# Dense products of a graph network as three fp16 products, on one Trainium2 core

## The chip, the cores and the metric

The kernel runs on one core of a Trainium2 chip, in one launch. The metric is the device time in microseconds (us), the median of several runs. The core has TensorE (PE, matrix products; its weight loads are listed as PEld), VectorE (DVE), ScalarE (ACT), GpSimd (POOL) and SyncE (SP, which here only issues DMAs). All work from the on-chip memory SBUF; PE writes its sums to PSUM banks.

## The reference

Two layers over a graph of 1250 nodes with 512 features and 21250 edges with 128 features. `_mlp` is a product, layernorm, ReLU and a second product.

```python
xn = _layernorm(x, axis=-1)
x = x + _L0_gnn_ref(xn, ...) + _L0_mix_ref(xn[None], ...)[0]        # graph attention, linear attention
x = x + _L0_ffn_ref(_layernorm(x, axis=-1)[None], ...)[0]           # experts
xn = _layernorm(x, axis=-1)
x = x + _L1_gnn_ref(xn, edge_attr_128, ...) + _L1_mix_ref(xn[None], ...)[0]
x = x + _L1_ffn_ref(_layernorm(x, axis=-1)[None], ...)[0]

def _L0_ffn_ref(x, Wg, W, V, W2):                                   # 8 experts of 64, the best 2 per node
    topv, topi = jax.lax.top_k(jnp.einsum('bsd,de->bse', x, Wg), 2)
    w = jax.nn.softmax(topv, axis=-1)
    gw = jnp.sum(w[..., None] * jax.nn.one_hot(topi, E, dtype=x.dtype), axis=-2)
    for e in range(n_experts):
        h = jax.nn.silu(jnp.einsum('bsd,df->bsf', x, W[e])) * jnp.einsum('bsd,df->bsf', x, V[e])
        y = y + gw[..., e:e + 1] * jnp.einsum('bsf,fd->bsd', h, W2[e])

def _L1_gnn_ref(h, edge_feat, edge_index, ...):
    kv_in = jnp.concatenate([h[src], edge_feat], axis=-1)
    k, v, q = _mlp(kv_in, hk_...), _mlp(kv_in, hv_...), _mlp(h, hq_...)
    logits = jnp.sum(q[dst] * k, axis=-1) / np.float32(np.sqrt(HEAD))
    # softmax of the logits over the edges of each node, out = weighted sum of v
    out = _mlp(jnp.concatenate([out, h], axis=-1), no_...)
    return out + h

def _L1_mix_ref(x, W_qkv, W_proj, b_proj):                          # q, k, v = x W; out = q (k^T v) / (q sum k)
    q_, k_ = jax.nn.relu(q) + scale, jax.nn.relu(k) + scale

def _L1_ffn_ref(x, Wr, W1, b1, W2, b2):                             # 8 experts take 128 nodes each
    vals, idx = jax.lax.top_k(jax.nn.softmax(x_flat @ Wr, axis=0).T, 128)
    h = jax.nn.gelu(jnp.einsum('ecd,edf->ecf', x_flat[idx], W1) + b1[:, None, :], approximate=False)
    output = zeros.at[idx].add(vals[..., None] * (jnp.einsum('ecf,efd->ecd', h, W2) + b2[:, None, :]))
```

## The kernel before

The nodes are ten tiles of 125 (`P`, `T`), the 512 features four blocks of 128 (`KC`). The program is a row of blocks with a barrier between them; within one, each engine has its own list of instructions, written out by hand in program order, and waits on semaphores. An engine never passes an instruction that waits.

The first block (0 to 417 us) holds the layernorm, linear attention and graph attention of the first layer. Its last part normalises each node tile, PE flips it (four transposes, L398) and ACT copies it to `xnT`, features on the partitions. The same class `Layernorm` does this after every layer: `moments`, `normalise`, `flip`, `copy`.

`experts` (call 0): the router, ten tiles with 8 columns (L1097); DVE ranks the logits to gates. The first layer runs feature block by feature block: 20 units of 128 features x 250 nodes, each with the products of both matrices (L1114), SiLU by ACT (L1077) and a multiplication by DVE (L1049). Then 20 units more bring the gates onto the hidden values: a product with the selector `sel` spreads a gate over 64 partitions (L1129) and DVE multiplies (L1057). Only then come the ten second-layer products (L1135). In DVE's gaps the next block's weights have their column means taken off (`centre_ahead`).

`node_tables` (568 to 742 us): three products per node tile (L1377) for the node's part of keys, values and queries; keys and values go through a ring of four rows (`trow`) to memory by SP's queue (L1280), behind the loads of three second-layer matrices (L1264). The queries go through the class `NodeMlp`: `act`, `dve` and `pe` first flip all ten tiles with ReLU (L1194, L1175), and then make all ten second products (L1201). DVE also splits the edge weights to fp16 (`edge_weights`, L1296).

`edge_pass` twice (742 to 2133 us): 170 chunks of 125 edges each, gathered from the tables. These products are already three fp16 products with high and low parts. Neither pass changes.

`linear_attention` (2133 to 2318 us): keys and values per node tile (L544), queries per 128 features x 250 nodes (L589), then the small products and the output.

`node_output` (2318 to 2495 us): the node's half of the first product (L2018), repair of the sums of nodes whose edges cross chunks (one-hot matrices `oOT`, `oOH`, L2030, L2036, L2042), the other half (L2050), and `NodeMlp` again (L1194, L1201), whose output goes into the last layernorm.

`experts` (call 1, from 2495 us): router, first layer with Gelu (L1089), and beside it DVE picks for each expert the 128 largest of 1250 gates by 16 rounds of max and replace (L1039, L1040); then gates by `sel` (L1129, L1057) and second layer with the bias rows (L1135, L1138).

## Time and profile before

| | |
|---|---|
| median of 3 runs | 2635.74 us (2634.83 to 2637.76) |
| profiled execution, its own time | 2637.04 us |
| its span, first to last instruction | 2635.3 us |
| PE busy | 2478.0 us, 94% |
| weight loads | 1545.0 us, 59% |
| DVE busy | 1842.6 us, 70% |
| ACT busy | 1370.3 us, 52% |
| POOL busy | 1111.3 us, 42% |
| mean granted clock of PE | 0.947 |

Busy times of the engines overlap. A matmul of fp32 operands stands in the trace as two instructions, so a product of four blocks has eight. The duration of one matmul holds its way through the array; the price of a row of them is read from start to start.

### The profile page before, as it was taken

To read this page: it belongs to the slowest core of one execution; us is meant where nothing else is said; L and a number is where in the kernel's file an instruction comes from. 1 tells how busy PE (TensorE), PEld (TensorE's weight loads), DVE (VectorE), ACT (ScalarE), POOL (GpSimd) and SP (SyncE) were. 2 spreads that over 40 slices of the span, in tenths; PEclk is the share of its full clock that TensorE was granted. 3 is DMA by queue.
4 is the path that set the end of the run, shared out by engine and by line. 5 is a ranking of instruction groups with operands and counts; after the bars stand their busy time and mean duration, and the time that the engine had idled before them with its cause. 6 is when DMAs were issued, how large, how long until landed. Compare 5 with 4: busy or idle time off the path is not lost. (4 is left out here: it accounts for less than half of the span.)

```text
span 2635.3 us, 38733 instructions
## 1 busy us (share of the span) xinstructions
PE 2478.0 (94%) x10706; PEld 1545.0 (59%) x10706; DVE 1842.6 (70%) x4402; ACT 1370.3 (52%) x3790; POOL 1111.3 (42%) x887
## 2 busy tenths in 40 slices
PE   5999899999879999999997999999999989999869
PEld 3564347744346666666664666666666646554453
DVE  6473653342569999999997999999999932335581
ACT  1110311110258888888887888888888810002310
POOL 6777320000056666666654666666666510010000
PEclk9998898899889999999998999999999999889888
DMA  8000122032055555555545554444444420050001
GB/s 243 2 2 1 37 66 76 1 69 78 22 139 159 160 157 160 160 161 158 158 126 128 113 113 100 96 96 94 96 95 97 81 64 0 0 79 1 0 1 39
DMA packets 281703, 225.90 MB, mean 86 GB/s; under 512 B 181860, under 2 KB 225634, under 8 KB 281623
## 3 DMA queue, kind: packets, MB, share of 16 engines
q0 software_dynamic: 157760, 135.99, 20.4%
q1 hardware_dynamic: 121800, 82.53, 13.9%
q10 hardware_dynamic: 2063, 6.40, 0.8%
q8 instruction: 38, 0.62, 0.1%
q14 instruction: 42, 0.34, 0.1%
HBM read 203.63 MB, written 62.11 MB: 101 GB/s over the span
## 5 line engine op out<-in xcount | busy, mean ns | idle before, releaser
L1771 PE MATMUL pey<-W2Ev,erT 128*125 128x512 f16 x2040 | 468.9, 379 | 0.0
L1771 PE MATMUL pey<-W2Ek,erT 128*125 128x512 f16 x2040 | 468.7, 379 | 0.0
L1502 POOL DMA_INDIRECT hg<-hidden_k,srci x170 | 213.3, 1255 | 436.1 <-POOLq L1259 382.4
L1771 PEld LDWEIGHTS pey<-W2Ek,erT 128*125 128x125 f16 x2040 | 273.3, 136 | 136.2 <-issue 0.6
L1771 PEld LDWEIGHTS pey<-W2Ev,erT 128*125 128x125 f16 x2040 | 273.1, 136 | 135.9 <-issue 0.4
L1502 POOL DMA_INDIRECT hg<-hidden_v,srci x170 | 209.6, 1233 | 241.2 <-DVE ehs L1531 226.6
L1531 DVE TENSOR_TENSOR ehs<-peh,hg 125x512 f32<-125x512 f32 x340 | 235.2, 692 | 83.5 <-PE peh L1753 75.3
L1683 ACT ACTIVATE esq<-ehs 125x512 f32<-125x512 f32 x340 | 214.2, 630 | 139.9 <-DVE ehs L1531 139.9
L1509 POOL DMA_INDIRECT eqg<-queries,dsti x170 | 206.0, 1212 | 161.4 <-DVE logits L1574 160.2
L1515 POOL DMA_INDIRECT aggregate<-etot,scati x170 | 232.3, 1366 | 69.6 <-issue 51.7
L1694 ACT ACTIVATE er<-pet,edge_bek,edge_gk 128x125 f32<-128x125 f32 x680 | 250.8, 447 | 0.3 <-PE pet L1761 0.3
L1694 ACT ACTIVATE er<-pet,edge_bev,edge_gv 128x125 f32<-128x125 f32 x680 | 250.9, 447 | 0.0
L199 POOL DMA_INDIRECT counts<-cnum,cidx x170 | 205.0, 1206 | 66.0 <-issue 51.5
L1542 DVE TENSOR_TENSOR erT<-er,erT 128x500 f16<-128x500 f32 x340 | 227.6, 670 | 0.0
L1700 ACT ACTIVATE erT<-er 128x500 f16<-128x500 f32 x340 | 211.0, 620 | 10.8
L1554 DVE TENSOR_SCALAR exh<-ehs,ers 125x512 f32<-125x512 f32 x340 | 208.0, 612 | 0.6
L1761 PE MATMUL pet<-ident,exh 125*128 125x125 f32 x1360 | 204.1, 272 | 0.0
L1761 PEld LDWEIGHTS pet<-ident,exh 125*128 125x128 f32 x1360 | 171.1, 142 | 53.6 <-issue 2.4
L1678 ACT ACTIVATE efT<-ef 128x125 f16<-128x125 f32 x340 | 102.4, 301 | 51.8 <-DMA ef<-in_edge_attr 51.8
L1616 DVE SCALAR_TENSOR_TENSOR ewv<-pey,logits 125x512 f32<-125x512 f32 x170 | 114.3, 672 | 3.1 <-PE pey L1771 3.0
L1562 DVE TENSOR_TENSOR eprod<-pey,eqg 125x512 f32<-125x512 f32 x170 | 114.3, 672 | 2.5 <-PE pey L1771 2.5
L1569 DVE TENSOR_REDUCE ered<-eprod 125x16 f32<-125x512 f32 x170 | 115.4, 679 | 0.1
(387 smaller groups left out, 4169.0 us busy)
## 6 DMA issues: line engine op xcount, KB each, us to landing
ef<-in_edge_attr SPq DMA_DIRECT2D x340, 64.0 KB, 4.4
edr<-in_dst SPq DMA_DIRECT2D x170, 61.0 KB
counts<-shared ACTq DMA_DIRECT2D x1, 3750.0 KB, 13.8
aggregate<-shared SPq DMA_DIRECT2D x1, 2937.0 KB, 21.7
shared<-counts SPq DMA_DIRECT2D x10, 273.4 KB
counts<-cnum,cidx POOLq DMA_INDIRECT x170, 2.6
hg<-hidden_k,srci POOLq DMA_INDIRECT x170, 5.7
eqg<-queries,dsti POOLq DMA_INDIRECT x170, 5.5
```

The lines of the kernel that those rows point to most:

```text
L199: g.indirect_dma_start(out=self.cnt[:, :], out_offset=bass.IndirectOffsetOnAxis(ap=self.cidx[:, c:c + 1], axis=0), in_=self.cnum16[:, c:c ...
L1502: g.indirect_dma_start(out=hg[:, u % RB, :], out_offset=None, in_=tab[mode][:, :], in_offset=bass.IndirectOffsetOnAxis(ap=env.srci[:, c:c ...
L1509: g.indirect_dma_start(out=qg[:, x % RB, :], out_offset=None, in_=tab["q"][:, :], in_offset=bass.IndirectOffsetOnAxis(ap=env.dsti[:, x:x + ...
L1515: g.indirect_dma_start(out=agg[:, :], out_offset=bass.IndirectOffsetOnAxis(ap=env.scati[:, x:x + 1], axis=0), in_=tot[:, x % RB, :], in_of ...
L1531: dve.tensor_tensor(hs[:, u % 2, :], pe_h[u % 2][0:P, :], hg[:, u % RB, :], ALU.add).then_inc(f["hs"], 1)
L1542: dve.tensor_tensor(rT[:, u % RB, 1, :], r32[:, u % RB, :], rT[:, u % RB, 0, :], ALU.subtract).then_inc(f["r_lo"], 1)
L1554: dve.tensor_scalar(xh[:, u % 2, :], hs[:, u % 2, :], rs[:, u:u + 1], None, ALU.mult).then_inc(f["xh"], 1)
L1683: act.activation(sq[:, :], hs[:, u % 2, :], ACT.Square, accum_out=ssq[:, u:u + 1]).then_inc(f["sq"], 1)
L1694: last = act.activation(r32[:, u % RB, sl(k)], pt[u % 2][:, sl(k)], ACT.Relu, scale=G[:, k:k + 1], bias=BE[:, k:k + 1])
L1700: act.activation(rT[:, u % RB, 0, :], r32[:, u % RB, :], ACT.Copy).then_inc(f["r_hi"], 1)
L1761: last = pe.transpose(pt[u % 2][:, sl(k)], xh[:, u % 2, sl(k, 128)], env.ident[0:P, 0:P])
L1771: last = pe.matmul(py[u % 2][0:P, :], rT[:, u % RB, r, sl(k)], W2[:, w2, k, :], start=(k == 0 and r == w2), stop=(k == KC - 1 and r == 1))
```

## The change

Behind the graph attention every dense product of node features is made of three fp16 products. Operand a is kept as a high part (rounded to fp16) and a low part (a minus the high part, in fp16); high x high, high x low and low x high are summed in PSUM. Weights are scaled by 64 (`UP`) so that their low parts stay in range, and the scale is taken off when PSUM is read. ACT writes the high part (`high`), DVE the low part (`low`), and the weights' halves overwrite the fp32 weights from one block further ahead (`gap`), so a split of block k waits for that of block k - gap. Six things change with it:

- the last steps of `Layernorm` give both parts (`copy`, `low`);
- the first experts go node tile by node tile: products with 512 hidden columns, SiLU, the multiplication, then the gates as factors of rows (a node has one gate per expert), a flip, and the second product; the pass with `sel` is gone;
- `NodeMlp` joins flips and second products in one loop (`squares`, `relu`, `normalise`, `low`, `flip`, `product`);
- the last experts are node by node too, biases as rows in fp16;
- one-hot matrices and what they sum in `node_output` are fp16;
- weights of the coming block are split inside the block before, where they are loaded by then.

```diff
+TERMS = ((0, 0), (0, 1), (1, 0))
+
+def product3(pe, to, left, right, blocks, last=True):
+    for k in range(blocks):
+        for a, b in TERMS:
+            ins = pe.matmul(to, left(a, k), right(b, k), start=(k == 0 and a == b), stop=(last and k == blocks - 1 and a == 1))
+    return ins
+
+class Halves:
+    def high(self, act, k):
+        if k >= self.gap:
+            act.wait_ge(self.lo, k - self.gap + 1)
+        act.activation(self.half[:, k, 0, :], self.full[:, k, :], ACT.Copy, scale=self.scale).then_inc(self.hi, 1)
+
+    def low(self, dve, k):
+        dve.wait_ge(self.hi, k + 1)
+        dve.scalar_tensor_tensor(self.half[:, k, 1, :], self.full[:, k, :], self.scale, self.half[:, k, 0, :], ALU.mult, ALU.subtract)\
+           .then_inc(self.lo, 1)
...
 class Layernorm:
+    def low(self, dve, t):
+        dve.wait_ge(self.s["xn_hi"], self.b - T + t + 1)
+        hi, lo = (self.env.xn16[:, r, :, sl(t)] for r in range(2))
+        dve.tensor_tensor(lo, self.flipped(t), hi, ALU.subtract).then_inc(self.s["xnT"], 1)
...
 linear attention, call 1
+        if self.split:
+            act.wait_ge(s["mix_kv_weights"], 16 * 3)
+            for k in range(KC):
+                for n in "kv":
+                    self.split[n].high(act, k)
...
+        if split:
+            pe.wait_ge(split["k"].lo, KC)
...
 first_experts, VectorE
+                for t in range(T + 10):
+                    if 5 <= t < T + 5:
+                        i = t - 5
+                        dve.wait_ge(f["hT_hi"], i + 1)
+                        dve.tensor_tensor(hT[:, i % SLOTS, 1, :], pt[:, 0:KC * P], hT[:, i % SLOTS, 0, :], ALU.subtract).then_inc(f["hT"], 1)
+                    if 9 <= t < T + 9:
+                        ln.low(dve, t - 9)
+                    if t < T:
+                        dve.wait_ge(f["act"], t + 1)
+                        dve.wait_ge(f["v_ps"], t + 1)
+                        dve.tensor_tensor(h[:, t, :], pv[t % 2][0:P, :], ab[:, t % 2, :], ALU.mult).then_inc(f["h"], 1)
...
+                    for i in {1: (0,), 3: (1,), 5: (2,), 6: (3, 4, 5)}.get(t, ()):
+                        centre_ahead(dve, ahead, i)
...
 first_experts, TensorE
+                for t in range(T + 8):
+                    if t < T:
+                        left = lambda r, k: xn16[:, r, k, sl(t)]
+                        if t >= 2:
+                            pe.wait_ge(f["act"], t - 1)
+                        product3(pe, pa[t % 2][0:P, :], left, W1.part(), KC).then_inc(f["a_ps"], 1)
+                        if t >= 2:
+                            pe.wait_ge(f["h"], t - 1)
+                        product3(pe, pv[t % 2][0:P, :], left, WV.part(), KC).then_inc(f["v_ps"], 1)
...
 node_tables, VectorE
+                for i in range(T + 3):
+                    if i < T:
+                        mlp.normalise(dve, i)
+                    if 1 <= i <= T:
+                        mlp.low(dve, i - 1)
...
 node_output, TensorE
-                    for h in range(2):
-                        last = pe.matmul(pp[t % 2][0:P, :], OH[:, t, h, :], H[:, h, 0:D], start=(h == 0), stop=(h == 1))
+                    for i in range(4):
+                        last = pe.matmul(pp[t % 2][0:P, :], OH[:, t, i // 2, :], H16[:, i % 2, i // 2, 0:D], start=(i == 0), stop=(i == 3))
...
 node_output, VectorE, second MLP
+                for t in range(T + 4):
+                    if t < T:
+                        mlp.normalise(dve, t)
+                    if 1 <= t <= T:
+                        mlp.low(dve, t - 1)
+                    if 1 <= t <= 2 * KC:
+                        (ahead.W1 if t <= KC else ahead.W2).low(dve, (t - 1) % KC)
+                    if t >= 6:
+                        ln.low(dve, t - 6)
...
 last_experts, VectorE, behind the pick
+                    if t < T:
+                        dve.wait_ge(f["h"], t + 1)
+                        dve.tensor_tensor(by_expert(h[:, t, :]), by_expert(h[:, t, :]), gate[:, t, :].unsqueeze(2).to_broadcast([P, NE, D // NE]),
+                                          ALU.mult).then_inc(f["hs"], 1)
```

TensorE in the first experts, before. `pg` are router and gate products, `pa` the first layer, `py` the second, `fln` the flips of the layernorm.

```order
L1097 MATMUL pg_1<-WR_w,xnT 125x8 x40
L1114 MATMUL pa_1<-xnT,shared 128x250 x160
L1121 MATMUL pg_1<-ident,L 8x125 x10
L1129 MATMUL pg_1<-gwT,sel 128x250 x20
L1135 MATMUL py_1<-shared,h 125x512 x12
L398 MATMUL fln_1<-ident,XN 128x125 x4
L1135 MATMUL py_1<-shared,h 125x512 x4
```

The same engine and place now, the last node tile of the first layer and the first step behind it; `pa` and `pv` are the products with the two matrices, `pt` the flips of the hidden values.

```order
L145 MATMUL pa_1<-shared,xnT 125x512 x12
L145 MATMUL pv_1<-shared,xnT 125x512 x12
L1240 MATMUL pt_1<-ident,h 128x125 x4
L145 MATMUL py_1<-shared,hTe 125x512 x12
L456 MATMUL fln_1<-ident,XN 128x125 x4
L1240 MATMUL pt_1<-ident,h 128x125 x4
L145 MATMUL py_1<-shared,hTe 125x512 x12
```

The second product of a tile moved from behind all first products to a place five tiles behind its own first products; the last five stand after them.

VectorE in the second MLP of `node_output`, one tile, before (`opy` is the product in PSUM, `obv` a buffer).

```order
L1974 TENSOR_TENSOR obv<-opy_6,oB_w 125x512
L1976 TENSOR_TENSOR X<-X,obv 125x512
L362 BN_STATS ln_st_6<-X 125x6
L364 BN_AGGR ln_mv_6<-ln_st_6 125x2
L366 TENSOR_SCALAR ln_sd_6<-ln_mv_6 125x1
L371 RECIPROCAL ln_rs_6<-ln_sd_6 125x1
L373 TENSOR_SCALAR XN<-X,ln_mv_6,ln_rs_6 125x512
```

And now, one tile of the middle; `W_w` are weights of the last experts, `oaT` and `xnT` hold both parts.

```order
L1432 TENSOR_SCALAR XN<-XN,ors 125x512
L1437 TENSOR_TENSOR oaT<-osq,oaT 128x4x125
L165 SCALAR_TENSOR_TENSOR W_w<-W_w 128x512
L441 TENSOR_TENSOR xnT<-opa_6,xnT 128x4x125
L2276 SCALAR_TENSOR_TENSOR X<-opy_6,X 125x512
L410 BN_STATS ln_st_6<-X 125x6
L412 BN_AGGR ln_mv_6<-ln_st_6 125x2
L414 TENSOR_SCALAR ln_sd_6<-ln_mv_6 125x1
L419 RECIPROCAL ln_rs_6<-ln_sd_6 125x1
L421 TENSOR_SCALAR XN<-X,ln_mv_6,ln_rs_6 125x512
```

The normalisation of the MLP came into the loop, three subtractions were added, and one of two additions is gone (its bias is added to X by POOL beforehand).

## Rows read from the trace of the kernel before

**Rows 1.** Stages: length, busy us of PE, PEld, DVE, ACT, POOL, then clock, DMA

```profile
417.20:568.50 151.30, 145.77 (x570) 108.64 (x571) 63.52 (x142) 20.03 (x47) 0.00 (x0) 0.86 0.09 33
568.50:742.00 173.50, 152.70 (x360) 68.47 (x360) 70.53 (x122) 21.50 (x61) 0.77 (x1) 0.91 0.28 71
742.00:2133.00 1391.00, 1358.47 (x7184) 919.02 (x7184) 1256.44 (x2983) 1202.25 (x3432) 860.39 (x680) 0.98 0.51 125
2133.00:2317.90 184.90, 180.00 (x572) 103.27 (x572) 57.42 (x103) 9.16 (x18) 0.00 (x0) 0.93 0.07 22
2317.90:2494.60 176.70, 163.41 (x485) 85.72 (x486) 91.60 (x208) 36.50 (x95) 11.32 (x11) 0.88 0.20 30
2494.60:2635.30 140.70, 113.47 (x340) 63.29 (x340) 69.83 (x87) 13.22 (x24) 0.00 (x0) 0.83 0.06 19
```

**Rows 2.** PE in order of time, last experts: start, length, line, operands, [idle]

```profile
2563.49 17.38 PE L1129 MATMUL pg<-gwT,sel 8*128 8x250 f32 x40 [18.45 <-DVE gwT L1042]
...
2588.09 3.70 PE L1135 MATMUL py<-W_w,h 128*125 128x512 f32 x8
...
2592.76 3.70 PE L1135 MATMUL py<-W_w,h 128*125 128x512 f32 x8
```

**Rows 3.** PE in order of time: fp32 products of 512 and 250 columns

```profile
604.47 34.50 PE L1377 MATMUL pp<-tWv_w,xnT 128*125 128x512 f32 x80
...
2225.09 27.15 PE L589 MATMUL ring<-xnT,mixW_w 128*128 128x250 f32 x128
```

**Rows 4.** PE and weight loads in order of time, one chunk of the edges

```profile
1700.33 0.59 PE L1761 MATMUL pet<-ident,exh 125*128 125x125 f32 x4
1700.76 2.75 PE L1771 MATMUL pey<-W2Ev,erT 128*125 128x512 f16 x12
1703.35 0.60 PE L1796 MATMUL peo<-ewp,eS 125*125 125x512 f16 x2
1703.79 0.23 PE L1798 MATMUL ped<-weights_of_edges,eS 125*125 x2
1703.87 0.41 PE L1751 MATMUL peh<-W1Ev,efT 128*125 128x512 f16 x1
...
1703.85 0.14 PEld L1751 LDWEIGHTS peh<-W1Ev,efT 128*125 128x125 f16 x1
```

**Rows 5.** ACT in order of time: layernorm copy, ReLU of the MLP, table load

```profile
567.62 0.59 ACT L382 ACTIVATE xnT<-fln 128x500 f32<-128x500 f32 x1 [1.25 <-PE fln L398]
...
676.70 13.97 ACT L1175 ACTIVATE qhT<-qpt,qBE,qG 128x125 f32<-128x125 f32 x40 [1.58 <-PE qpt L1194]
...
2435.06 1.28 ACT L1171 ACT_TABLE_LOAD   x1
```

**Rows 6.** DVE in order of time, one tile at the experts' end

```profile
554.33 0.69 DVE L1060 TENSOR_TENSOR X<-X,py 125x512 f32<-125x512 f32 x1 [1.39 <-PE py L1135]
...
556.26 0.55 DVE L373 TENSOR_SCALAR XN<-X,ln_mv,ln_rs 125x512 f32<-125x512 f32 x1
```

**Rows 7.** DVE in order of time: centring, additions, rows into the ring

```profile
444.02 2.81 DVE L1212 TENSOR_REDUCE tm_w<-tWk_w 128x5 f32<-128x2560 f32 x1
...
568.51 6.11 DVE L1330 TENSOR_TENSOR X<-X,XN 125x512 f32<-125x512 f32 x10 [3.33 <-PEq L981]
...
596.56 0.69 DVE L1337 TENSOR_TENSOR trow<-pp,tBk_w 125x512 f32<-125x512 f32 x1 [11.80 <-DMA hidden_k<-trow]
598.53 0.69 DVE L1337 TENSOR_TENSOR trow<-pp,tBk_w 125x512 f32<-125x512 f32 x1 [1.28 <-DMA hidden_k<-trow]
```

**Rows 8.** PE in order of time: flips at half clock, 16-column products

```profile
679.73 1.06 PE L1194 MATMUL qpt<-ident,XN 125*128 125x125 f32 x4 [0.32 <-ACT qhT L1175]
...
2355.09 7.01 PE L2030 MATMUL opy<-oW,oOT 85*125 85x16 f32 x40 [0.53 <-DVE oW L1931]
2362.61 8.55 PE L2036 MATMUL opa<-oH,oOH 85*125 85x16 f32 x40 [0.51 <-DVE onodef L1939]
```

**Rows 9.** Busy time and clock behind the node output's first products

```profile
2354.60:2374.30 19.70, 18.70 (x84) 16.79 (x85) 5.31 (x14) 0.00 (x0) 10.15 (x10) 0.56 0.04 9
```

More of the change, by code:

```diff
@@ L103, in tensor, with halves @@
         return to
+    def halves(self, name, blocks, scale, *loads, split=None, place=None, gap=1):
+        if place is None:
+            place = self.ctx.enter_context(self.env.nc.sbuf_tensor(f"{name}_w{self.env.stage}", [128, blocks + gap, D], F32, side=self.side))
+            place = place[:, :, :]
+        to = Halves(self.env, f"{name}{self.env.stage}", place, split or blocks, scale, gap)
+        to.full = place[:, gap:gap + blocks, :]
+        for part, array in loads:
+            self.loads.append((part(to.full), array, self.ready))
+        return to
     def start(self, sp, first=0, last=None):
@@ L952, in experts, with both_parts, first_experts @@
+def both_parts(act, dve, full, half, hi, lo, n):
+    if act is not None:
+        act.activation(half[0], full, ACT.Copy, scale=UP).then_inc(hi, 1)
+    if dve is not None:
+        dve.wait_ge(hi, n)
+        dve.scalar_tensor_tensor(half[1], full, UP, half[0], ALU.mult, ALU.subtract).then_inc(lo, 1)
+SLOTS = 3
+def first_experts(env, w, ahead):
     env.stage += 1
-    nc, X, xnT = env.nc, env.X, env.xnT
-    f = {n: env.sem("ffn_" + n) for n in ("weights", "gate_ps", "gate", "gateT_ps", "gwT", "a_ps", "act", "h", "gb_ps", "hs", "y_ps", "x",
-                                          "step", "exp", "out")}
```

827 lines of the change are left out of this document (514 added, 313 removed).

## The prediction

> **What bounds the kernel now.** I read the engines' busy time by stage first, since the change touches five stages and leaves the longest alone [rows 1]: the first layer (0 to 417 us) and the two passes over the edges (742 to 2133 us, 1391 us) keep their instructions. The reader is to see that in the five others TensorE (PE) is busy 146 of 151, 153 of 174, 180 of 185, 163 of 177 and 113 of 141 us, VectorE (DVE) about half of that, ScalarE (ACT) less. So PE sets those stages, except for 57 us in the last one, where DVE picks the gates (up to 2563.4 [rows 2]) and PE has run dry. Next I read PE in order of time: a product of one 125-node tile, 128x512 in fp32 over four blocks, stands as eight half instructions and takes 34.34 us / 10 = 3.43 us [rows 3].
>
> **The unit of the change.** The edge passes show the price of three fp16 products: 12 matmuls of 512 columns, each with its own weights, start at 1700.76 and the next work starts at 1703.35, so 2.59 us [rows 4]. A product gets 0.84 us cheaper. For 250 moving columns fp32 needs 27.1/16 = 1.69 us [rows 3]. fp16 there is not in the trace; the bounds are the 16-column pair in the edge pass (0.08 us for two, their weight loads included) [rows 4], which gives 12 x 0.04 = 0.5 us, and the 512-column price, 2.59 us. Between them I scale by columns, 1.27 us: 0.42 saved, bounds -1.2 and +0.9 per product.
>
> What pays for it: every operand is split in two, an ACT copy (0.59 us for 500 values [rows 5]) and a DVE subtraction (0.69 us, 0.61 start to start where they don't depend on each other [rows 6, 7]). So the question in each stage is whether DVE, with one or two such operations more per tile, still stays under the cheaper PE.
>
> **Experts of the first layer (151.3 us before).** Entry: the last layernorm tile gets a subtraction, then the router weights are split: 2 us. Router: 36 matmuls over 1250 columns, 12 x 1250 columns; by the 216 ns for 512 columns 6.3 us, double at half clock (this stage had 0.86 of the clock on the mean [rows 1]; a tile's four flips take 1.06 us at half clock [rows 8], 0.59 at full [rows 4]). I take 9.5. The weights of both first matrices are split beside it (8 subtractions, 5.8 us), hidden. Then PE: 20 products, 51.8 us; 5 second-layer products, 13; 8 sets of four flips at 0.43 (start to start [rows 4]), 3.4; gates' transposes 1: 69.2 us. DVE in these ten steps: h 7, rank and weigh 6, centring 18.4 (5.1 each for two matrices, their column sum alone 2.81 [rows 7], 4.15, and three biases at 1.35), splits 7, gates 5.5, the first layernorm tiles 12: 56, under PE but bunched; I find it within a microsecond of PE at the steps with centring, no stall beyond. Tail: after the last first-layer product, five more second-layer products of 2.59 + 2 x 0.43 = 3.45 us of PE per tile. DVE per tile: X, moments and normalise 554.33 to 556.81 = 2.5 us [rows 6], the two subtractions 1.3, for two tiles also gates 0.65: 3.8 to 4.5. Here DVE sets the pace: six tiles, plus the last chain (normalise, flip, copy, subtract), 29 us. Sum 2+9.5+69.2+29 = 110, with 2 us of handovers 112: **39 saved**. That pass with `sel` (20 broadcasts and 20 multiplications) is gone, which is in this.
>
> **Node tables (568.5 to 736, 167.5 us before).** Here the DMA is late next. The fifth row waits 11.8 us for the ring's first store, and the following rows come every 2.0 us [rows 7]; the stores stand behind 3 MB of loads on SP's queue, which the change leaves. Row 4 comes 28 us after the stage begins, so PE, four tiles ahead, stops after its eighth product at 20.8 us and goes on at 28.7. From there 22 products: 57 us, to 85.7. The rest of the gap (8 us of 25) is the part of the gain that the stores keep. DVE meanwhile has rows, 4+4 splits, edge weights (2.0 + 2 x 2.3) and flags: 0.7 us x 22 + 14 + 5, under 57. Then 2.3 us to the first normalised tile as before. The joined second MLP: 11 us until the first result (flip at half clock 1.06, ReLU 13.97/10 = 1.4 and copy 0.6 [rows 5], subtraction, product), then per tile DVE 0.4 + 0.65 + 3 x 0.7 = 3.3 against PE 0.43 + 2.59 = 3.0 and ACT 2.1; the last tiles 2.6: 30 us. Sum 129.5: **38 saved**, of which 12.9 us of separate flips and 5.7 us behind the edge weights (now split earlier).
>
> **Second linear attention (185 us).** PE now first waits for its weights: ACT and DVE split keys and values, seven subtractions, 5.6 us, not hidden. Then 20 x 0.84 = 16.8 and 20 x 0.42 = 8.4 saved; the rest is untouched. DVE has 2.3 us per 7.76 us tile and takes on 9.2 + 8 us: room. **19.5 saved.**
>
> **Node output (177 us).** The first product run (34.8 us of PE) shrinks to 26, but DVE's work between its tiles is 16.8 us after 2331.96: it ends 28 us into the stage, not 35.8: 7.5 saved. The 16-column products take 7.0 and 8.6 us [rows 8]; in fp16 by the pair of rows 4 1.7 us, at most as long as now; with the extra splits of H (ACT 1.3, DVE 1.3, partly beside) I take 7 off. The sums: PE 5.58 us per tile (1.72 + 0.43 + 3.43) goes to 3.88, DVE has 6 x 0.7 = 4.3: DVE sets, 10 x 1.28, less the longer end of the chain, 8 saved. The second MLP: DVE 0.4 + 0.65 + 0.65 (weights of the last stage) + 0.65 + 2.5 = 4.85 per tile against PE 3.45, before 3.86 plus 12.9 us of flips and 5 to the first product: 57 becomes 55. **24.5 saved.**
>
> **Last experts (141 us).** The pick (57 us of DVE) stays and starts no sooner; the first layer is hidden under it as now. Before, 71.9 us followed it: 17.4 of broadcasts and then 4.67 us per tile [rows 2]. After it: transposes and first multiplication 3.0, flip, copy, gate split in ACT and DVE (1.3 + 1.5) and two subtractions ahead of the first product, about 10.5 in all; ten tiles of 0.43 + 15 x 0.216 = 3.67 us, 36.7; 4.5 for a start at half clock; 5 for the last addition and store as now: 56.7. **15 saved.**
>
> **Sum.** 39+38+19.5+24.5+15 = 136. In three stages PE will have gaps in each tile, and the trace shows half clock around such waiting (0.56 on the mean from 2354.6 to 2374.3 us [rows 9]); I take off 7 us for one more stretch of 14 us at half clock. 2635.3 - 129 = 2506 us of span; the profiled execution took 1.7 us more than its span and 1.3 more than the median: **2507 us**.
>
> **Two rules of the skill.** The trace has a load of 125 fp16 columns at 0.14 us, beside the matmuls [rows 4]. The Trainium skill, "TensorE: Matmul & The Clock Gate", section LDWEIGHTS (loading the stationary operand) and its list of what overlaps, states that a load takes columns/1.2 ns and overlaps matmuls in flight only for other row groups; by that an estimate of 12 x (0.216 + 0.104) = 3.8 us per product would beat 3.43 and make this change slower. Rows 4 contradict it: 12 in 2.59 us.
> A table load of ACT takes 1.28 us [rows 5]; in the first experts the order has ten in place of three, since SiLU and square root alternate. ACT then has 5.7 us in a PE step of 8.6. The Trainium skill, "ScalarE: Activation LUTs", section Table sets: the hidden batching unit, asks for batching by set at about 2.7 us a switch; by that ACT would fill 8.6 us of the step, an estimate of some 3 us more. The row decides.
>
> **Rivals.**
> - DVE's tails don't bind, PE sets all: the tails of the experts, tables, sums and second MLP give 5+3+4+14 us, 2481. For: DVE's independent operations start 0.61 us apart [rows 6, 7]; against: the 2.5 us chain per tile. Chance 0.06.
> - The clock stays at half in the loops that DVE paces: PE per tile 6.9 instead of 4.2 (6 tiles), 6.0 instead of 3.3 (8), 6.9 instead of 4.85 (10): 16+21+20 less the 7, 2557; half of it 2530. For: PE's idle gaps in each tile; against: at half clock PE is busy without gap, and the stage of 1358 us busy in 1391 had 0.98 of the clock [rows 1]. Chance 0.13.
> - Handovers: the joined loops pass a tile PE, ACT, DVE, PE with in-order queues; 0.5 us more on each of 50 tiles gives 2532. Chance 0.13. Its extreme is the case on the other side: the loops run serially. In the tables a tile is then 0.6+2.0+0.7+2.75+2.1 = 8.1 us, not 3.3; with about 4.5 us more on all 50 tiles +225, 2730. It is slower than before from 2.6 us per tile on. For: one PSUM bank for flips in the first experts; against: every loop sets a product between a flip and its use. Chance 0.03.
> - The change doesn't do what it says at 250 columns: uncovered loads there, 12 x (0.106+0.136) = 2.9 us, 20 x 1.6 = 33 us more, 2540. Chance 0.04.
>
> **Chances.** The forecast 0.61, its own range 2490 to 2525. The range for 8 in 10 runs from 2486 to 2540. 0.2% (5 us) is about what a measurement here can tell from no change: faster 0.95, same 0.02, slower 0.03.
>
> **What would show it.** Products of 12 in 2.59 us; tables' PE waiting at about its ninth product for a row held by a store; the experts ending near 530, the edge passes 73 to 80 us earlier and again 1391 long; PE's first product of the attention 5 to 6 us later in its stage; DVE over 90% busy in the second MLP of the node output; 55 to 60 us after the pick. Wrong if the edge passes change length, or if a tile in the joined loops takes over 1 us longer than said.

## The result, and the profile after

The changed kernel takes 2488.34 us, median of 4 runs (2487.28 to 2489.11), against 2635.36 (2634.83 to 2637.76, 4 runs) before: a ratio of 0.9438, 95% interval 0.9426 to 0.9449. It is faster by 147 us. The forecast was 2507, so 18.7 us of the gain were not foreseen; the time lies in the range for 8 in 10, just below the forecast's own range of 2490 to 2525. The profiled execution took 2488.13 us, its span 2486.4, which is 148.9 us less than the span before.

From the page of the changed kernel, first its busy times, then the granted clock in tenths over 40 slices:

```profile
PE 2291.2 (92%) x11098; PEld 1472.2 (59%) x11098; DVE 1911.9 (77%) x4486; ACT 1445.0 (58%) x3890; POOL 1124.1 (45%) x897
...
PEclk9998899989799999999998999999999998998988
```

PE lost 187 us of work and the span only 149: DVE and ACT took on 69 and 75 us, and PE now waits more. The same stages as in [rows 1], with the same columns:

```profile
417.20:530.20 113.00, 98.75 (x487) 62.46 (x487) 83.04 (x162) 44.08 (x73) 0.00 (x0) 0.94 0.12 45
530.20:666.50 136.30, 114.58 (x520) 72.10 (x520) 75.11 (x121) 40.18 (x87) 0.71 (x1) 0.91 0.35 91
666.50:2060.20 1393.70, 1356.17 (x7184) 916.59 (x7184) 1259.57 (x2990) 1206.57 (x3440) 860.02 (x680) 0.98 0.51 125
2060.20:2218.90 158.70, 153.71 (x732) 98.86 (x733) 68.42 (x121) 18.75 (x35) 0.01 (x1) 0.93 0.07 20
2218.90:2366.20 147.30, 117.66 (x604) 77.87 (x604) 112.25 (x241) 49.41 (x115) 24.11 (x21) 0.90 0.22 36
2366.20:2486.40 120.20, 86.34 (x376) 47.82 (x376) 74.91 (x88) 18.90 (x30) 0.00 (x0) 0.84 0.07 22
```

Subtracted from [rows 1]: 38.3 us in the experts, 37.2 in the node tables, -2.7 in the edge passes (they hold the wait for the attention's weights, 5.6 us, so the passes themselves are 2.9 shorter), 26.2 in the attention (20.6 with that wait), 29.4 in the node output, 20.5 in the last experts. The sum is 148.9. The last column but two is the clock: 2 x (1 - clock) x length is the time at half clock. Before it comes to 42 + 31 + 56 + 26 + 42 + 48 = 245 us, now to 14 + 25 + 56 + 22 + 29 + 38 = 184.

**The price of a product** [rows 3, 4]. PE in order of time, the second attention's queries and one tile of the node output's sums loop:

```profile
2133.94 20.65 PE L145 MATMUL ring<-xnT,mixq_w 128*128 128x250 f16 x192
...
2277.98 2.75 PE L145 MATMUL opy<-oW_w,oaT 128*125 128x512 f16 x12
2280.57 1.03 PE L2353 MATMUL opp<-oHh,oOH 85*125 85x512 f16 x4
...
2281.86 2.75 PE L145 MATMUL opy<-oW_w,oaT 128*125 128x512 f16 x12
```

Twelve matmuls of 512 columns start at 2277.98 and the next work at 2280.57: 2.59 us, as in [rows 4]. 192 of 250 columns take 20.65 us, 1.29 us for twelve, with a load of weights for each. A tile of this loop takes 3.89 us (2281.86 to 2285.75 for the next product), and PE has no gap in it.

**The node tables' wait** [rows 7], now 15.0 us for DVE and 6.7 for PE:

```profile
542.33 0.69 DVE L1582 SCALAR_TENSOR_TENSOR trow<-pp,tBk_w 125x512 f32<-125x512 f32 x1 [1.30 <-PE pp L145]
...
558.65 0.69 DVE L1582 SCALAR_TENSOR_TENSOR trow<-pp,tBk_w 125x512 f32<-125x512 f32 x1 [15.02 <-DMA hidden_k<-trow]
```
```profile
549.69 2.97 PE L145 MATMUL pp<-tWk_w,xnT 128*125 128x512 f16 x13
559.39 7.68 PE L145 MATMUL pp<-tWk_w,xnT 128*125 128x512 f16 x24 [6.74 <-DVE trow L1582]
```

**The node output** [rows 8]. First four rows of PE before that were not shown, then the same work after:

```profile
2353.77 0.79 PE L2024 MATMUL opy<-ident,opk 16*85 16x16 f32 x4 [0.78 <-DVE XN L1900]
...
2371.00 2.05 PE L2042 MATMUL opp<-oH,oOH 85*125 85x512 f32 x2
...
2437.49 1.07 PE L1194 MATMUL opt<-ident,XN 125*128 125x125 f32 x8 [3.92 <-DVE XN L1185]
```
```profile
2236.73 2.80 PE L145 MATMUL opy<-oW_w,xnT 128*125 128x512 f16 x12 [2.09 <-DVE XN L2181]
...
2242.04 9.67 PE L145 MATMUL opy<-oW_w,xnT 128*125 128x512 f16 x36 [2.51 <-DVE XN L2181]
2252.50 0.79 PE L2335 MATMUL opy<-ident,opk 16*85 16x16 f32 x4 [0.78 <-DVE XN L2181]
2254.25 2.48 PE L2341 MATMUL opy<-oW4h,oOT 85*125 85x16 f16 x40 [0.96 <-DVE oW4h L2214]
2258.35 4.41 PE L2347 MATMUL opa<-oHh,oOH 85*125 85x16 f16 x40 [1.62 <-DVE onodef L2224]
2262.61 3.65 PE L2353 MATMUL opp<-oHh,oOH 85*125 85x512 f16 x8
...
2313.82 1.08 PE L1446 MATMUL opt<-ident,XN 125*128 125x125 f32 x8 [3.92 <-DVE XN L1432]
```

**The last experts** [rows 2]. The router, the first work behind the pick, and the first second-layer product:

```profile
2366.20 7.06 PE L145 MATMUL pg<-xnT,WRh_w 128*8 128x512 f16 x24 [2.14 <-DVE WRh_w L1076]
...
2431.47 2.26 PE L1365 MATMUL pg<-ident,gwT 8*125 8x8 f32 x10 [24.00 <-DVE gwT L1307]
...
2441.30 4.49 PE L145 MATMUL py<-W_w,hTe 128*125 128x512 f16 x12
```

### The profile page after: what moved, and what is told of

It reads as the page before. It is cut to its first block and busy times, and to the rows that moved or that the text cites. A ratio compares the mean times of both kernels' runs of the same rounds, so it can differ in the third digit from the quotient of the medians.

```text
span 2486.4 us, 39768 instructions
## 1 busy us (share of the span) xinstructions
PE 2291.2 (92%) x11098; PEld 1472.2 (59%) x11098; DVE 1911.9 (77%) x4486; ACT 1445.0 (58%) x3890; POOL 1124.1 (45%) x897
## 5 line engine op out<-in xcount | busy, mean ns | idle before, releaser
L1793 POOL DMA_INDIRECT aggregate<-etot,scati x170 | 232.2, 1366 | 69.8 <-issue 52.0
L1915 DVE TENSOR_TENSOR ewp<-ewv,ewp 125x512 f16<-125x512 f32 x170 | 115.4, 679 | 0.1
```

What stands on the lines that cost most here:

```text
L1793: g.indirect_dma_start(out=agg[:, :], out_offset=bass.IndirectOffsetOnAxis(ap=env.scati[:, x:x + 1], axis=0), in_=tot[:, x % RB, :], in_of ...
```

## The experiments

All are the changed kernel with one edit. The table gives the stages of each profiled execution, from PE's rows: up to the first product of the router, the experts, tables and edges (up to the attention's first product), attention, node output, last experts. The first column, which no edit touches, varies by 4.8 us; so single medians tell little under 3 us, and I read the stages. A stage that an edit leaves alone repeats within 0.5 us, except the tables and edges, where filled_sums has 3.0 us more than the changed kernel though its edit lies behind them. Beside the first four runs the kernel before took 2636.6 us, beside the next four 2635.2 and beside the last four 2636.9, so sets of runs agree within 1.7 us.

| kernel | median us (runs) | to router | experts | tables, edges | attention | node output | last |
|---|---|---|---|---|---|---|---|
| changed | 2488.3 (2487.3 to 2489.1) | 420.6 | 109.6 | 1530.5 | 158.2 | 147.3 | 120.2 |
| four_terms | 2594.9 (2593.2 to 2596.5) | 422.6 | 134.2 | 1556.6 | 182.8 | 163.8 | 134.3 |
| two_terms | 2428.1 (2427.0 to 2430.6) | 421.6 | 105.4 | 1514.2 | 134.7 | 143.3 | 107.1 |
| mlps_apart | 2513.1 (2510.5 to 2514.6) | 421.2 | 109.9 | 1544.4 | 158.2 | 157.4 | 120.3 |
| pool_splits | 2493.8 (2492.0 to 2498.3) | 420.9 | 109.9 | 1530.7 | 158.2 | 149.2 | 121.4 |
| stores_first | 2484.1 (2483.3 to 2485.6) | 418.9 | 109.8 | 1526.9 | 158.4 | 147.1 | 120.6 |
| early_split | 2488.0 (2482.7 to 2489.4) | 418.5 | 109.7 | 1525.4 | 157.4 | 149.5 | 120.6 |
| takes_spread | 2491.2 (2488.6 to 2492.4) | 423.2 | 109.9 | 1530.2 | 158.5 | 147.0 | 120.6 |
| gates_later | 2486.3 (2485.3 to 2490.0) | 421.0 | 109.9 | 1530.4 | 158.4 | 147.1 | 117.5 |
| filled_pick | 2485.7 (2483.2 to 2489.7) | 421.3 | 109.9 | 1530.8 | 158.2 | 147.3 | 116.5 |
| filled_sums | 2491.0 (2486.4 to 2494.4) | 423.1 | 109.9 | 1533.5 | 158.6 | 147.0 | 120.7 |
| all_but_spread | 2475.8 (2473.8 to 2476.4) | 420.8 | 109.9 | 1522.1 | 157.4 | 149.5 | 114.3 |
| all_with_spread | 2471.5 (2467.2 to 2475.7) | 419.1 | 109.8 | 1522.4 | 158.8 | 145.0 | 114.7 |

### The cheaper product, or the new order?

```diff
-TERMS = ((0, 0), (0, 1), (1, 0))
+TERMS = ((0, 0), (0, 1), (1, 1), (1, 0))     # four_terms
+TERMS = ((0, 0), (1, 0))                     # two_terms
```

> The changed kernel with a fourth fp16 product (low by low) in every dense product behind the graph attention: 16 matmuls of 512 columns, 16 x 0.216 = 3.46 us, where fp32 took 3.43. So the new order of the work stays and the cheaper product goes. Theory A (TensorE sets the pace of the joined loops, so the cheaper product is most of the gain): experts +24 us (30 products at 0.86, less the tail, plus the router), node tables +28 (30 products less the 6.7 us that TensorE waits for a store there, plus 10 in the MLP), linear attention +24 (20 x 0.86 + 16 x 0.43), node output +15, last experts +11: 102 us, 2590 us. Theory B (the gain is the new order: joined loops, gates as row factors; VectorE paces what is left): under 50 us more, below 2540. The clock is part of it: if fewer waits of TensorE mean fewer stretches at half clock, there will be fewer of them than in the changed kernel, and the sum comes out 5 to 10 us lower than 102.

> The changed kernel with only two of the three fp16 products (high by low is left out, so the result is less exact): 8 matmuls, 1.73 us. It takes 0.86 us off each product. Theory A (TensorE sets the pace): the linear attention gets 24 us shorter, the first run of the node tables up to the waiting for stores gains nothing (the ninth product still waits for the store), its rest 22 x 0.86 less what VectorE needs; the second MLP of the node output gains nothing since VectorE's 4.56 us per tile stays; last experts 10 x 0.6; first experts 15; in all about 60 us, 2428 us. Theory B (VectorE paces all joined loops): only the linear attention gains, 24 us, 2464 us. If emptier stretches bring half clock, the gain is smaller than 60 and the trace shows more of it.

four_terms came to a ratio of 0.984 to before (0.9823 to 0.9856), 106.6 us above the changed kernel; theory A said 102. By stages the profiled spans grew by 24.6, 26.1, 24.6, 16.5 and 14.1 us, where 24, 28, 24, 15 and 11 were expected. So of the 147 us about 107 are the price of the product, and about 41 are everything else in the change: with products at the old price it is still 41 us faster than before. The rest holds the new order, the passes with `sel` that are gone and the small fp16 products of the node output, less the splits; no run separates these. two_terms gave 60.2 us where 60 were expected, but not in the places that were expected:

```profile
421.60:527.00 105.40, 79.09 (x354) 49.14 (x355) 81.81 (x159) 42.40 (x71) 0.00 (x0) 0.87 0.13 48
...
2175.90:2319.20 143.30, 96.22 (x484) 62.12 (x484) 110.37 (x241) 48.73 (x115) 24.11 (x21) 0.85 0.23 37
```

The experts (first row) gave 4.2 us, not 15, the node output (second row) 4.0; the last experts gave 13.1, not 6. PE in order of time shows where the experts lose it, and what the joined MLP of the tables does:

```profile
448.66 2.84 PE L145 MATMUL pv<-shared,xnT 128*125 128x512 f16 x8 [3.68 <-DVE h L1155]
...
461.17 1.07 PE L1240 MATMUL pt<-ident,h 125*128 125x125 f32 x4 [4.86 <-DVE hTe L1149]
...
619.34 0.65 PE L1446 MATMUL qpt<-ident,XN 125*128 125x125 f32 x4 [0.66 <-DVE XN L1432]
...
622.37 0.65 PE L1446 MATMUL qpt<-ident,XN 125*128 125x125 f32 x4 [0.66 <-DVE XN L1432]
```

In the experts PE waits 3.68 and 4.86 us for DVE, behind the first two blocks of centring; the first of them starts 3.7 us late, since DVE itself waits for a load there. The ten steps up to the fifth second-layer product take 66.1 us in place of 69.8, though they hold 25 products, 21.6 us less work; the tail takes 33.0 in place of 31.7, and the stage has 27 us at half clock, not 14. In the tables' MLP a tile takes 3.03 us with two terms, 3.03 with three and 3.89 with four. In the node output's sums it is 3.84, 3.89 and 4.75 us, and in its second MLP 4.56 with two and with three. So in the first two loops DVE and PE take the same time with three terms, and in the third DVE sets the pace. What a product costs more, a stage pays; what it costs less, the experts, the joined MLP and the node output hardly give back. Theory A holds upwards, and downwards only in the attention, the first run of the tables and the last experts.

### What joining the second MLPs gave

```diff
-for t in range(T + 2):
-    if t < T: mlp.flip(pe, t)
-    if t >= 2: mlp.product(pe, t - 2)
+for t in range(T): mlp.flip(pe, t)
+for t in range(T): mlp.product(pe, t)      # and so on DVE, ACT and in the node output
```

> The changed kernel with the two second MLPs taken apart again: all ten flips first, then all ten products (three fp16 products kept). Theory (what the joining gave, by the prediction's numbers): the flips run at ScalarE's pace, 4 ReLUs and a copy, 2.0 us a tile, 20 us, then ten products; in the node tables 20 + 26 + 5 against 32 joined, +17 us; in the node output VectorE's work of the second part (addition, moments, normalise, split: about 3.3 us a tile) beside 3.0 of TensorE, so 20 + 35 against 52, +5 to +8: together +22 to +25, 2511 us. Rival: flips at TensorE's pace (0.43 us) hidden, so that joining gave little: under +10, below 2498. Rival 2: TensorE idle 75% of the flips puts the clock at half for the products behind, which would add up to 5 us in each MLP: 2521.

24.7 us more: 13.9 in the tables, where 17 were expected, and 10.1 in the node output, where 5 to 8 were. The sum is the theory's in part because these two misses cancel, and the second rival has a share in it. These windows are the MLPs alone; first apart (tables, node output), then joined:

```profile
622.60:681.60 59.00, 38.05 (x160) 24.00 (x160) 31.34 (x51) 21.02 (x52) 1.35 (x2) 0.74 0.15 49
2327.70:2391.00 63.30, 43.50 (x201) 29.02 (x202) 45.02 (x99) 32.11 (x80) 0.00 (x0) 0.74 0.00 1
```
```profile
621.60:667.40 45.80, 32.65 (x160) 21.42 (x160) 30.20 (x51) 21.49 (x52) 1.31 (x2) 0.84 0.20 62
2313.80:2366.20 52.40, 38.81 (x200) 26.01 (x200) 43.86 (x99) 32.86 (x80) 0.00 (x0) 0.90 0.00 1
```

The clock is 0.74 apart and 0.84 and 0.90 joined: half clock for 31 and 33 us against 15 and 10. While the flips run alone PE waits 0.9 to 1.5 us for each tile, here one in the node output:

```profile
2348.10 1.10 PE L1446 MATMUL opt<-ident,XN 125*128 125x125 f32 x4 [1.47 <-DVE XN L1432]
```

In the node output's joined loop PE waits too, 0.9 us in most tiles, and no stretch at half clock lies in it behind its first tile. That speaks against the term of 7 us in the prediction.

### VectorE's load moved to GpSimd

```diff
-if 1 <= t <= 2 * KC: (ahead.W1 if t <= KC else ahead.W2).low(dve, (t - 1) % KC)
+g.tensor_scalar(full[k], full[k], UP, None, ALU.mult)         # GpSimd, 8 times
+g.tensor_tensor(half[k][1], full[k], half[k][0], ALU.subtract)
```

> The changed kernel with the eight subtractions that split the last stage's weights moved from VectorE to GpSimd (a multiplication and a subtraction each there), in the second MLP of the node output. Theory (VectorE paces that loop, 4.56 us per tile; one subtraction of 0.61 to 0.69 less leaves 3.9 us against 3.45 of TensorE): 8 x 0.6 = 5 us less, 2483.5 us. Rival 1 (TensorE or the handovers pace it): no change, 2488. Rival 2 (GpSimd beside VectorE slows it, or GpSimd is late with W1, which the router and first layer of the last stage need): slower, 2490 or more, with VectorE's operations longer than 0.7 us in that stretch.

5.5 us more in the median (3.9 in the profiled execution, the fastest of the four), and the node output 1.9 us longer, not 5 shorter. The groups of DVE in its second MLP, first changed kernel, then this one (operands, count, busy us, mean ns, idle):

```profile
L1437 DVE TENSOR_TENSOR oaT<-osq,oaT 128x500 f16<-128x500 f32 x10 | 6.8, 676 | 4.7 <-ACT oaT L1424 4.7
...
L421 DVE TENSOR_SCALAR XN<-X,ln_mv,ln_rs 125x512 f32<-125x512 f32 x10 | 5.5, 546 | 0.4
L1432 DVE TENSOR_SCALAR XN<-XN,ors 125x512 f32<-125x512 f32 x9 | 4.3, 480 | 0.0
```
```profile
L1437 DVE TENSOR_TENSOR oaT<-osq,oaT 128x500 f16<-128x500 f32 x10 | 8.8, 881 | 5.9 <-ACT oaT L1424 5.9
...
L421 DVE TENSOR_SCALAR XN<-X,ln_mv,ln_rs 125x512 f32<-125x512 f32 x10 | 6.7, 673 | 0.4
L1432 DVE TENSOR_SCALAR XN<-XN,ors 125x512 f32<-125x512 f32 x9 | 5.5, 607 | 0.0
```

Three of DVE's operations get longer, by 205, 127 and 127 ns on the mean, while the additions that read PSUM (L2276 before, L2274 here: 683 and 679 ns) stay. That is 4.5 us, of the 8 x 0.68 = 5.5 us that were taken off DVE. One of them, L421 at 2330.01, took 1.38 us in place of 0.55, beside a subtraction of GpSimd from 2329.95 to 2331.10. The Trainium skill, "SBUF — State Buffer", section SBUF: two separate sides, states that VectorE and GpSimd share one pair of ports under an exclusive lock, for VectorE's operations in a two-port mode or with two inputs in SBUF; by that rule these operations would wait and the additions not, and the trace agrees. With it the half clock ahead of and in the loop lasts longer (20.5, 10.2 and 3.4 us in place of 17.1 and 6.8); how much of the loss is that isn't separated. Rival 2 holds.

### The stores of the node tables

```diff
-more.start(sp)                      # 3 MB of weights ahead of everything
+more.start(sp, 3); more.start(sp, 1, 2)
 ...                                 # behind store 0: the second edge matrix,
+if n == 0: more.start(sp, 2, 3)     # behind store 5: the MLP's
+if n == 5: more.start(sp, 0, 1)
```

> The changed kernel with the node tables' 3 MB of loads spread out on SP's queue: the small ones and one edge matrix first, the other edge matrix behind the first store, the MLP's matrix behind the sixth. Theory (the 6.74 us that TensorE waits at its ninth product, and VectorE's 15.0 us for row 4, are the first store standing behind the loads): the wait goes, the stage is 6 to 7 us shorter, 2482 us. Rival (the stores only wait elsewhere: a row behind the later loads, or the edge matrices now come late to ScalarE and with them the last products' weights): the wait moves to a later product, within 2 us of 2488.

4.3 us less in the median, 3.6 in the stage: between the two. The one wait became two:

```profile
553.00 2.80 PE L145 MATMUL pp<-tWk_w,xnT 128*125 128x512 f16 x12 [1.79 <-DVE trow L1588]
557.65 2.80 PE L145 MATMUL pp<-tWk_w,xnT 128*125 128x512 f16 x12 [1.85 <-DVE trow L1588]
```
```profile
552.26 0.69 DVE L1588 SCALAR_TENSOR_TENSOR trow<-pp,tBk_w 125x512 f32<-125x512 f32 x1 [10.08 <-DMA hidden_k<-trow]
```

The row that waits for the first store stands 23.6 us behind the stage's first product, not 28.4, with one of the 3 MB ahead of that store instead of all. So the loads ahead were part of the wait. SP's own rows show another part: DVE has the first row ready 6.9 us into the stage, but SP issues the store only at 14.4 us (17.9 in the changed kernel), behind the matrices, six small loads and ten of indices, and DVE's wait for it ends 9 to 11 us later in both. What moving the small loads would give was not tried.

### The attention's weights, the additions, the gates

```diff
 chunks(act, step, LAST)             # early_split: end of the second edge pass
+for k in range(KC):
+    for n in "kv": ahead.halves_of[n].high(act, k)      # DVE: .low, and out of the attention
 
 for h in range(2): last = dve.tensor_scalar(OT[:, t, h, :], ...)
+if t in (2, 7): take_xn(5 + t // 5, 6 + t // 5)         # takes_spread; so for OH: 7, 8
 
-if t == 1: both_parts(None, dve, gwT[:, :], ...)        # gates_later: behind hT's halves,
+if t == 2: both_parts(None, dve, gwT[:, :], ...)        # PE waits behind its 12 products
```

> The changed kernel with the keys' and values' weights of the second linear attention split at the end of the pass over the edges, where ScalarE and VectorE are idle while the last scatters land, instead of at the head of the attention. Theory (the 5.6 us that the change added there are latency of nine operations on two engines that TensorE waits for): its first product 8.1 us after its last of the edge pass, as before the change, not 13.6; 5 to 5.6 us less, 2483 us. Rival (the clock: the same stretch of half clock then lies over more of the products, so that half of it comes back): 2 to 3 us less, 2486.

> The changed kernel with the node output's additions of the first products' results (seven to nine) put between the one-hot rows that VectorE builds, instead of in groups ahead of and behind them. Theory A (the prediction's 7.5 us for this run, of which 2.2 came, are lost in the two waits of TensorE, 2.09 and 2.51 us, behind VectorE's blocks of 4 us): both waits go, 4 to 4.6 us less, 2484 us. Theory B (VectorE's whole work up to the peak weights sets the end): the waits only move and under 1 us comes back, 2488. Since the last result is needed at once, and VectorE is idle for 2.1 and 1.9 us before the last two, A is the likelier.

> The changed kernel with the split of the gates in the last stage (1.23 us on ScalarE, 1.45 on VectorE) and TensorE's wait for it moved behind the first tile's own halves and its 12 products. Theory (the 9.8 us from the end of the pick to the first second-layer product are a chain in which these two stand, with a flip's copy behind them): the first product about 4 us sooner, 2484.5 us. Rival (the half clock holds there for a fixed time, so the products that come sooner run at half speed): 2 us less, 2486.5.

early_split does at its place what was expected:

```profile
2053.61 2.79 PE L145 MATMUL ring<-mixk_w,xnT 128*125 128x512 f16 x6 [8.83 <-PEq L84]
```

PE waits 8.83 us, not 13.62: 4.8 saved, and 0.8 in the attention, but the node output came out 2.2 longer. Its stretches at half clock last 20.5, 10.2 and 10.2 us in place of 17.1, 6.8 and 6.8, and they lie on products: the first of the sums takes 4.13 us in place of 2.81, the first of the MLP 4.50 in place of 4.05. The median moved by 0.4 us; runs of one kernel differ by up to 6.7 here, so what stays in the end is not settled by this run. takes_spread removed one of the two waits (2.51 us; the other, 2.08, stays, since the fifth addition stands behind DVE's work on the peaks), gave 2.7 us up to the sums, and lost 2.5 behind them, again at 20.5 and 10.2 us of half clock. The size is B's, under 1 us, but the wait went and did not move. The first product of the sums in the changed kernel, in this one and in gates_later:

```profile
2274.04 2.81 PE L145 MATMUL opy<-oW_w,oaT 128*125 128x512 f16 x12
```
```profile
2274.14 4.31 PE L145 MATMUL opy<-oW_w,oaT 128*125 128x512 f16 x12
```
```profile
2273.17 3.74 PE L145 MATMUL opy<-oW_w,oaT 128*125 128x512 f16 x12
```

gates_later leaves the node output alone, and so does stores_first. In both its 36 matmuls ahead of the small products take 7.98 us, not 9.67, since the 3.4 us at half clock there lie ahead of them; the sums begin 1.7 us sooner, the half clock lasts 20.5 and 10.2 us, and the stage ends within 0.2 us of the changed kernel. So a shorter way to the sums was lost behind them without any edit too, and beside these two takes_spread reaches the sums only 1.1 us sooner, not 2.7.

gates_later gave 2.7 of 4 in its stage and 2.1 in the median, the rival's 2: its first product stands 7.4 us behind the pick's end, not 9.8, and still runs at half clock, 4.13 us:

```profile
2432.27 2.26 PE L1365 MATMUL pg<-ident,gwT 8*125 8x8 f32 x10 [24.00 <-DVE gwT L1307]
...
2439.62 4.13 PE L145 MATMUL py<-W_w,hTe 128*125 128x512 f16 x12
```

### The clock by itself

```diff
+for i in range(n): pe.matmul(bank, left, right, start=True, stop=True)   # result not read
+# filled_pick: 108 ahead of the gates' transposes, 4 and 12 behind them
+# filled_sums: 4, 7 and 18 in the waits ahead of the node output's sums
```

> The changed kernel, with TensorE kept busy by products whose result nobody reads while VectorE picks the gates of the last stage: 108 matmuls of 512 columns (23.3 us) in its 24.0 us of waiting, and 4 and 12 more in its two waits behind the pick. The trace has 34.1 us at half clock from 2411.0 us, 13.8 of them behind the pick's end. Theory (half clock follows idle time of TensorE and costs what stands in its chain: the gates' transposes 2.26 us, flips 1.93 and 1.10, the first product 4.49 instead of about 2.8): 3 to 5 us less, 2484 us. Rival (TensorE's speed isn't on the path there, ScalarE's and VectorE's latencies are): only the first product's 1.7 us, 2486.5. If the clock falls all the same in the 10 us behind the pick, nothing.

> The changed kernel, with TensorE kept busy in its three waits ahead of the node output's sums: 4, 7 and 18 matmuls of 512 columns (0.9, 1.5 and 3.9 us) whose result nobody reads, where it waits 0.96, 1.62 and 4.11 us. The trace has 17.1 us at half clock from 2257.4 us and 6.8 at the head of the MLP. Theory (these waits bring the half clock, and 40 small products at 4.41 us, eight of 512 columns at 3.65 and the first product and flips stand in the chain): the small products take 2.2 us, the eight 1.8, 4 to 6 us less, 2483.5 us; the fill costs up to 1 us where it lasts longer than the wait. Rival (the clock falls a stage later instead, as where the additions were spread, which gave 2.7 us in one place and lost 2.5 in the next two): within 2 us of 2488.

Filling the wait at the pick did away with its half clock:

```profile
2424.79 7.29 PE L1085 MATMUL py<-W_w,xnT 128*125 128x512 f16 x33
2432.63 1.25 PE L1372 MATMUL pg<-ident,gwT 8*125 8x8 f32 x10 [0.55 <-DVE gwT L1313]
...
2440.60 2.75 PE L145 MATMUL py<-W_w,hTe 128*125 128x512 f16 x12
```

Transposes 1.25 us in place of 2.26, the first product 2.75 in place of 4.49, the stage 3.7 us shorter, as the theory said; the median, 2.7 us lower with five runs from 2483.2 to 2489.7, lies between it and the rival. filled_sums gave 0.3 us in its stage: the seven matmuls put in there ran at half clock themselves (3.23 us, 0.46 each), the small products as before, 4.38 us. The clock had fallen already, in spite of the 0.9 us of fill ahead. The median is 2.7 us above the changed kernel, so neither the theory nor the rival (within 2 us) has it; 3.0 of that are in the tables and edges, where half clock lasts 6.4 us longer.

### All together

> The changed kernel with the loads spread, the attention's weights split early, the gates' split later, and both fills (the second wait behind the pick is shorter now, so 4 and 2 matmuls there). Where the parts add: 4 (measured) + 3 to 5 (5.6 measured in its stage, half of it lost behind) + 2.7 + 4 + 4 = about 17 to 19 us less, 2470 us. Rival (the clock takes back what shorter chains give, as in the single runs): 10 us less, 2478.

> The kernel before with the additions spread between the one-hot rows as well. Alone this gave 2.7 us at its place and lost 2.5 behind it, where the half clock lasted 20.5 and 10.2 us instead of 17.1 and 6.8. If it was the clock that took them back, here, where the waits behind are filled, they stay: 2 to 3 us less than the same kernel without it, 2468. If not the clock but VectorE's order took them, the two come out within 1 us of one another.

The first came to 2475.8 us, 12.6 less than the changed kernel: between theory and rival. Tables, edges and attention gave 9.2 us and the last experts 5.9, about as added up; the fills ahead of the sums gave none of their 4, and the node output stayed 2.2 us longer. The seven fills there ran at half clock too (3.18 us), but the 40 small products behind them at full, 2.43 us in place of 4.41; even so the sums begin where they did, 51.4 us into the stage, and their first product takes 4.26 us. With the additions spread as well it is 2471.5 us, ratio 0.9373 to before (0.9361 to 0.9386): 16.9 us below the changed kernel and 4.3 us below the one without (whose ratio is 0.9388, 0.9376 to 0.9401; the intervals overlap). In the node output the spreading is worth 4.5 us here and 0.3 alone. The half clock in this stage adds up to 44 us where they were spread alone, 34 in the changed kernel and in the one without them, and 31 here. That fits a clock that took the gain back in the single run, but the sum of the half clock alone does not set the stage: early_split has 44 us and the kernel without spreading 34, and both take 149.5 us. It matters whether it falls on products or on waits. With one profile of each, the share of the clock in the 4.5 us is not shown.

## Why the prediction was right, and by what it was off

**Right: what sets the pace, and the unit.** A product is 2.59 us, one of 250 columns 1.29 for 1.27 scaled. four_terms shows the price of a product in nearly every stage at the size that PE's rows give. The Trainium skill, "TensorE: Matmul & The Clock Gate", section LDWEIGHTS (loading the stationary operand) and its list of what overlaps, gives the estimate of 3.8 us a product that the prediction set aside. The loops of the changed kernel contradict it too: 12 loads and 12 matmuls in 2.59 us, and at 250 columns, with half the time to hide a load, in 1.29.

**Experts** 39 forecast, 38.3 measured. The pieces hold as well: entry and router 11.6 us (11.5 said), the ten steps 69.8 (69.2), the tail 31.7 (31). In two_terms the tail gets no shorter with cheaper products, as a tail that DVE paces would. But the ten steps, which the forecast gave to PE with DVE 13 us below it, gave back only 3.7 of 21.6 us there: DVE's centring, a load that it waits for and more half clock took the rest, so PE's lead in these steps was small. The ten table loads took 1.28 us each, and PE waits for ACT nowhere in these steps. **Node tables** 38, 37.2, in part by luck. The stop at the ninth product, 20.8 to 28.7 us into the stage by the forecast, was from 22.5 to 29.2. The 22 products behind it ended at 88.5 us, not 85.7, and the rest took 40.4 us where 43.8 were put, so two misses of about 3 us cancel. The joined MLP took 3.03 us a tile, not DVE's 3.3; the forecast's own terms for DVE add up to 3.15, and two_terms shows DVE's own pace, 3.03, the same as PE's. **Attention** 19.5, 20.6, with the 5.6 us at its head measured as 5.57. **Edge passes** 0, 2.9: their instructions did not change; the stretch at half clock near their middle lasts 17.1 us in place of 23.9, and half of the difference is 3.4. In filled_sums it lasts 23.9 us again, in takes_spread 20.5, so this part of the gain varies between executions of the same instructions and is not shown to be the change's.

**Node output** 24.5, 29.4. Four steps, in the order of the rows above. The first product run: 7.5 said, 2.2 came (35.8 to 33.6 us). The step that failed is "it ends 28 us into the stage", which counted DVE's work as a sum and left out that the additions stand in groups between it, so that PE waits 2.09 and 2.51 us for a bank; another 1.7 us is half clock on its last products. The small products: 7 said, 7.1 measured (2353.77 to 2371.00 is 17.2 us, 2252.50 to 2262.61 10.1). The sums: 8 said, 15.3 came. "DVE has 6 x 0.7 = 4.3" was the mis-sized term: DVE's operations start 0.59 to 0.72 us apart, and two_terms shows 3.84 us for the six, just under PE's 3.89. The mean of [rows 7], 6.11 us for ten, had pointed to it. That is 0.39 us a tile, 3.9 of the 7.3 us; the other 3.4 fall to the term "less the longer end of the chain", which took 4.8 us off without a row behind it; how much of that is the clock isn't separated. The second MLP: 2 said, 4.7 came, again by a price of DVE put too high (4.56 us a tile, not 4.85).

**Last experts** 15, 20.5. "The pick stays and starts no sooner" was the step that failed. DVE's first reduction of the pick stood 13.2 us behind the router's start and now stands 9.6:

```profile
2375.79 1.44 DVE L1296 TENSOR_REDUCE mx<-LT 8x1 f32<-8x1250 f32 x1 [8.04 <-ACT LT L1334]
```

The router in fp16 is 3.2 us shorter (11.3 to 8.15), and its result is now copied by ACT. Behind the pick the forecast had 56.7 us and 55.0 came; a tile there takes 3.95 us, not 3.67 (2.68 for the twelve, 0.79 for the gates' three and 0.48 for the flip, where 2.59, 0.65 and 0.43 were put), while the chain to the first product was 9.8 us, not 10.5, and half clock cost the first product 1.8 us, not 4.5.

**The term that failed most is the 7 us taken off for the clock.** "In three stages PE will have gaps in each tile, and the trace shows half clock around such waiting." The gaps are there, but half clock after 417 us fell from 245 to 184 us. In the experts it went from 42 to 14, where the passes with broadcasts are gone. mlps_apart shows it in the MLPs: with the flips by themselves ahead of the products the half clock is 16 and 22 us longer than in the joined loops, though PE waits in both. Without the 7, and with 3.89 us a tile in the sums and 4.56 in the second MLP, which are 4 and 3 us less, the forecast would have been near 2493. What the 61 us less at half clock are worth is not separated: filled_pick prices the 34.1 us at the pick, which the kernel before has too (37.5), at 2.7 to 3.7 us, since PE mostly waits there, and the 6.8 us that the edge passes lost are worth about 3.4.

**The rivals.** No joined loop ran serially. The half clock stayed in none of them. Handovers did not cost 0.5 us a tile: the tables' loop repeats every 3.03 us with 3.02 of work. The rival "PE sets all" (2481) was given 0.06 and lies 7 us from the measured time, the forecast 19. Its mechanism holds in part: in the sums and the tables' MLP PE and DVE take the same time, in the experts' tail and the second MLP of the node output DVE sets the pace.

## What to carry to other kernels

Where one engine is busy 90% of a stage, its start-to-start price times the count gives the gain to a few per cent (19.5 us for 20.6 in the attention); the errors come from where the price of the second engine is rounded up (take the mean of a run of independent operations, not the length of one) and from whether an early step ahead of a serial chain gets shorter too. Join a phase of short, dependent matmuls with a phase of long ones: besides the time hidden, less of it ran at half clock here. Before cheapening an engine's work further, try a run with the work left out: two_terms showed in three loops that the second engine was as slow as the first, or slower. Do not expect small shortcuts to add: several here gave most of their size at their place, and up to 2.5 us of it was gone further on.

## What was not expected of the hardware

108 filling matmuls in a wait of 24 us kept the clock at full and saved 2.7 us in the median. Behind eleven in two short waits between products of 16 columns, those products ran at full clock in one of three kernels only: 40 of those small products took 4.4 us at half clock, 110 ns each, in filled_sums and all_with_spread as without fills, and 2.43 us in all_but_spread. At full clock 40 of them took 2.48 us, 62 ns each, and not the 40 ns that the pair of [rows 4] suggested. And GpSimd is no free place for element-wise work beside a loop that VectorE paces: 16 operations there stretched three kinds of VectorE's by 127 to 205 ns on the mean.
